# A transformer layer on eight cores: the second attended group moved from last to last but one, layernorms moved earlier, another start

**Trace summary.** The page is one execution under the profiler, slowest core; times in us unless marked ns, Lnnn a source line. Parts: engine busy times, 40 slices in busy tenths (PEclk is TensorE's granted clock), DMA queues, the critical chain, the costliest instruction groups (busy, mean ns, idle before and its releaser), DMA issues.

```text
span 662.4 us, 11401 instructions; the slowest of 8 cores (649.9 to 662.4 us)
## 1 busy us (share of the span) xinstructions
PE 617.8 (93%) x3784; PEld 298.9 (45%) x3784; DVE 321.3 (49%) x634; ACT 178.7 (27%) x312; POOL 95.8 (14%) x169
## 2 busy tenths in 40 slices
PE   5889999999699999999999999999959999999795
PEld 2434444444344555555444444444424455555442
DVE  4464355344426565556645354563613455455442
ACT  2222111111025454555001101100103545455200
POOL 4303012211202122000111012111200111000010
PEclk9789999999899999999999999999969999999899
DMA  9999936888617975900178129909962935300031
GB/s 185 208 193 228 210 92 188 169 179 196 195 20 149 221 202 144 151 10 1 39 246 177 49 63 257 190 22 282 181 91 33 222 98 128 96 1 1 1 118 73
DMA packets 48536, 87.92 MB, mean 133 GB/s; under 512 B 23888, under 2 KB 24032, under 8 KB 47456
## 3 DMA queue, kind: packets, MB, share of 16 engines
q0 software_dynamic: 24544, 69.29, 45.4%
q1 hardware_dynamic: 23936, 17.90, 12.9%
HBM read 87.70 MB, written 16.84 MB: 158 GB/s over the span
## 4 chain that ended last, share of the span: by engine, by line
PE 76%; DMA 12%; DVE 5%; issue 3%; ACT 2%; POOL 1%; DVEq 0%; SPq 0%; POOLq 0%; ACTq 0%
PE PS L796 34%; PE PS L819 18%; PE PS L840 7%; PE PS L852 4%; PE PS L827 4%; DMA Wv<-wv 4%; DMA XN<-xn_tm 3%; PE PS L887 2%; DMA Wqk<-x 2%; DMA out<-res 2%; PE PS L871 2%; DMA XF<-x 1%; PE PS L874 1%; PE PS L907 1%; DVE nmx L1059 1%
## 5 line engine op out<-in xcount | busy, mean ns | idle before, releaser
L796 PE MATMUL PS<-XN,Wgu 128*128 128x512 bf16 x896 | 199.8, 381 | 0.0
L796 PEld LDWEIGHTS PS<-XN,Wgu 128*128 128x128 bf16 x896 | 87.3, 98 | 102.0 <-issue 1.8
L1112 ACT ACTIVATE sil<-PS 128x512 bf16<-128x512 f32 x64 | 38.2, 597 | 267.4 <-PE PS L796 244.1
L819 PE MATMUL PS<-W,HT 128*128 128x512 bf16 x448 | 107.1, 382 | 3.3 <-DVE HT L1024 3.3
L1153 ACT ACTIVATE Pb<-PS,nmx 128x128 bf16<-128x128 f32 (+3 forms) x128 | 58.7, 525 | 74.6 <-DVE nmx L1059 74.6
L1040 DVE TENSOR_TENSOR res<-PS,res 128x512 f32<-128x512 f32 x64 | 43.0, 688 | 56.0 <-PE PS L819 26.4
L819 PEld LDWEIGHTS PS<-W,HT 128*128 128x128 bf16 x448 | 42.9, 98 | 51.3 <-issue 4.6
L1059 DVE TENSOR_REDUCE nmx<-PS 128x2 f32<-128x256 f32 (+1 forms) x64 | 51.0, 817 | 18.6 <-PE PS L874 18.6
L840 PE MATMUL PS<-XN,Wqk 128*128 128x512 bf16 x256 | 59.8, 379 | 0.0
L796 PE MATMUL PS<-XN,Wsh 128*128 128x512 bf16 (+1 forms) x224 | 54.3, 404 | 2.8 <-ACT XN L1093 2.8
L653 POOL TENSOR_TENSOR rs<-ve,mhalf 128x1 f32<-128x1 f32 x32 | 20.2, 632 | 241.3 <-DVE ve L939 241.3
(11 more groups left out here) (98 smaller groups left out, 559.8 us busy)
## 6 DMA issues: line engine op xcount, KB each, us to landing
res<-x POOLq DMA_DIRECT2D x32, 512.0 KB, 7.1
out<-res POOLq DMA_DIRECT2D x32, 512.0 KB, 4.7
XF<-x POOLq DMA_DIRECT2D x24, 512.0 KB, 6.9
Wqk<-wqk POOLq DMA_DIRECT2D x16, 512.0 KB, 5.8
G<-gates SPq DMA_DIRECT2D x7, 1024.0 KB, 10.8
Wgu<-wgu POOLq DMA_DIRECT2D x8, 512.0 KB, 16.7
Wv<-wv POOLq DMA_DIRECT2D x4, 1024.0 KB, 16.7
W<-w POOLq DMA_DIRECT2D x1, 2560.0 KB, 23.0
```

What stands on the lines that cost most here:

```text
L796: ins = t_.matmul(PS[:, b, t0:512], w[:, ci, c0:c0 + P], xn[:, ci, t0:512], start=(ci == 0), stop=(ci == CI - 1))
L819: ins = t_.matmul(PS[:, b, :], h_of(g, u)[:, P * t:P * (t + 1)], W3[:, k, cols], start=(k == 0), stop=(k == 9 and not attended))
L1112: s.activation(out=sil[:, i % NSIL, :], in_=PS[:, BANK[step], :], func=AF.Silu).then_inc(a_sil, 1)
```

**Starting point.**

| what | value |
|---|---|
| time, median of 3 executions | 662.64 us (661.38 to 694.91) |
| profiled execution, its own time | 663.92 us |
| its span on the slowest core | 662.4 us (cores 649.9 to 662.4 us) |
| TensorE matmul busy | 617.8 us (93%) |
| VectorE, ScalarE, GpSimd busy | 321.3, 178.7, 95.8 us (49%, 27%, 14%) |
| chain that ended last, by engine | PE 76%, DMA 12%, DVE 5%, issue 3%, ACT 2% |
| HBM | 87.70 MB read, 16.84 MB written, 158 GB/s over the span |

**Task.**

```python
xn = _layernorm(x, axis=-1)
x = x + attn(xn, w_in, b_in, w_out, b_out) + ffn(xn, w1, w2, w3, ws1, ws2, ws3, wr)

# attn: x is (4, 8192, 1024); 16 heads; in each segment of 2048 tokens every 4th token
xi = x.reshape(b, 4, 2048, c)[:, :, 0::4, :]        # 512 attended tokens a segment
q, k, v = split(xi @ w_in.T + b_in)
p = softmax(causal(q @ k.T / sqrt(64)));  o = (p @ v) @ w_out.T + b_out
# the other tokens get zero from attn

# ffn: all tokens
shared = silu(xf @ ws1) * (xf @ ws2) @ ws3           # inner size 256
gate   = softmax(xf @ wr), the best 6 of 8, renormed
h      = silu(xf @ w1[e]) * (xf @ w2[e])             # 8 experts, inner size 128, all computed
routed = sum_e gate[e] * h[e] @ w3[e]
```

**Modification.** The second segment's plain group (1, 3) and attended group (1, 0) change places: group 6 is attended and group 7 is plain and last. The layernorms of the group after it go into the attended group's head pairs in both segments. In the last plain group the down products of the attended group before it begin ahead of the output projection (`dh`), there are no layernorms, and the shared unit `s1` comes last. The loads of the attention weights for the second segment are split in two and stand after units 3 and 5 of group 5. The layernorms of tiles 8 to 13 (groups 2 and 3) stand some units earlier, and those of tiles 14 and 15 after units 0 and 2 of group 2. At the start, tile 3's transpose is copied by VectorE and not ScalarE, the half-wide unit products (`ugh`, `uuh`, on the first 256 tokens) are made for `s1` too, there are more warming matmuls, and tiles 4 and 5 are normed and transposed in another order.

```diff
-GROUPS = ((0, 1), (0, 2), (0, 3), (0, 0), (1, 1), (1, 2), (1, 3), (1, 0))
+GROUPS = ((0, 1), (0, 2), (0, 3), (0, 0), (1, 1), (1, 2), (1, 0), (1, 3))
-SEG_OF = {3: 0, 7: 1}
+SEG_OF = {3: 0, 6: 1}
+ATT = (3, 6)
...
 def head_pair(seg, hp, g):
...
-    with_ln = early and seg == 0
...
-    if with_ln:
+    if early:
         yield ("ln_stat", n)
...
-    if with_ln:
+    if early:
         yield ("ln_norm", n)
...
 def plain_group(g):
     after_att = g - 1 in SEG_OF
+    last = g == NG - 1
+    n = 4 * (g + 1)
...
-    yield from unit(g, "s1")
+    if last:
+        yield ("dh", n - 8, 0)
+    else:
+        yield from unit(g, "s1")
     yield ("gate", g)
     if after_att:
         yield ("ot", SEG_OF[g - 1], 7)
-    yield ("ln_stat", 4 * (g + 1))
-    for m in range(4 * (g - 1), 4 * g):
+    if last:
+        yield ("dh", n - 8, 1)
+    else:
+        yield ("ln_stat", n)
+    for m in range(n - 8, n - 4):
         if after_att:
             yield ("bo", m)
         yield from down(m)
         if m % 4 == 0:
-            yield ("ln_norm", 4 * (g + 1))
+            if not last:
+                yield ("ln_norm", n)
             yield ("gb", g)
-        if m % 4 == 2:
-            yield from ln(4 * (g + 1) + 1)
-    if g == 6:
-        yield ("w", "att1")
+        if m % 4 == 2 and not last:
+            yield from ln(n + 1)
     for e in range(E):
         yield from unit(g, e)
-        if e in (0, 2):
-            yield from ln(4 * (g + 1) + 2 + e // 2)
+        if e in (0, 2) and not last:
+            yield from ln(n + 2 + e // 2)
+        if g + 1 == ATT[1]:
+            if e == 3:
+                yield ("w", "att1")
+            elif e == 5:
+                yield ("w", "att1b")
         if e % 2 == 1:
             yield ("hg", g, e // 2)
+    if last:
+        yield from unit(g, "s1")
...
 def first_groups():
     yield ("w", "s0")
-    yield ("warm", 20)
+    yield ("warm", 26)
...
-    yield ("warm", 4)
+    yield ("warm", 6)
...
+    yield ("warm", 5)
     yield ("w", "e01")
     yield ("ugh", 0, "s0")
     yield ("uuh", 0, "s0")
...
     yield ("w", "e23")
+    yield ("ugh", 0, "s1")
+    yield ("uuh", 0, "s1")
     yield from unit(0, "s0")
     yield ("router", 0)
     yield ("ln_stat", 4)
     yield from unit(0, "s1")
+    yield ("ln_norm", 4)
+    yield ("ln_stat", 5)
     yield ("rank", 0)
-    yield ("ln_norm", 4)
+    yield ("ln_norm", 5)
     yield from unit(0, 0)
+    yield ("xt", 4)
     yield ("gate", 0)
     yield ("w", "e47")
-    yield ("xt", 4)
-    yield ("gb", 0)
-    yield ("ln_stat", 5)
-    yield ("ln_norm", 5)
     yield from unit(0, 1)
     yield ("xt", 5)
+    yield ("gb", 0)
...
     yield from unit(0, 5)
     yield ("hg", 0, 2)
+    yield ("ln_stat", 8)
+    yield ("ln_norm", 8)
     yield from unit(1, 1)
+    yield ("xt", 8)
     yield from unit(0, 6)
     yield ("w", "res")
+    yield from ln(9)
...
     yield from unit(1, 3)
-    yield from ln(8)
+    yield ("xt", 10)
...
     yield from down(2)
+    yield from ln(12)
     yield from unit(1, 6)
-    yield ("xt", 10)
-    yield from ln(11)
     yield from down(3)
     yield from unit(1, 7)
-    yield ("xt", 11)
+    yield from ln(13)
     yield ("hg", 1, 3)
...
 def third_group():
...
-        if e % 2 == 0:
-            yield ("ln_stat", 12 + e // 2)
+        if e in (0, 2):
+            yield ("ln_stat", 14 + e // 2)
...
 def steps():
     yield from first_groups()
     yield from third_group()
-    for g in (3, 7):
...
-    yield ("dh", 28, 0)
-    yield ("pt", 1, 7, 2)
...
+    for g in range(3, NG):
+        if g in SEG_OF:
+            yield ("router", g)
+            yield from unit(g, "s0")
+            yield from unit(g, "s1")
+            yield from attention(SEG_OF[g], g)
+        else:
+            yield from plain_group(g)
     for m in range(28, 32):
-        yield ("bo", m)
         yield from down(m)
...
+TR_DVE = 3
...
                         elif what == "att1":
                             load_wqk(8)
+                            load_wv(2)
+                        elif what == "att1b":
                             load_wqk(9)
-                            load_wv(2)
...
+                    elif st == "xt" and at[0] == TR_DVE:
+                        (n,) = at
+                        t = n % 4
+                        v.wait_ge(p_tr, TR_NO[n] + 1)
+                        v.tensor_copy(xn_of(n // 4)[:, :, P * t:P * (t + 1)], ps_bf16(BANK[step])).then_inc(v_tr, 1)
```

More of the change, by code:

```diff
@@ L198, in first_groups @@
     yield from unit(0, 2)
+    yield ("ln_stat", 7)
     yield ("xt", 6)
-    yield ("ln_stat", 7)
     yield ("ln_norm", 7)
+    yield ("w", "x8")
     yield from unit(0, 3)
@@ L204, in first_groups @@
     yield ("hg", 0, 0)
-    yield ("w", "x8")
     yield from unit(0, 4)
@@ L217, in first_groups @@
     yield ("hg", 0, 2)
+    yield ("ln_stat", 8)
+    yield ("ln_norm", 8)
     yield from unit(1, 1)
+    yield ("xt", 8)
     yield from unit(0, 6)
     yield ("w", "res")
+    yield from ln(9)
     yield from unit(1, 2)
+    yield ("xt", 9)
     yield ("hg", 1, 0)
@@ L224, in first_groups @@
     yield ("hg", 0, 3)
+    yield from ln(10)
     yield from unit(1, 3)
-    yield from ln(8)
+    yield ("xt", 10)
     yield ("hg", 1, 1)
     yield from down(0)
+    yield from ln(11)
     yield from unit(1, 4)
-    yield ("xt", 8)
-    yield from ln(9)
+    yield ("xt", 11)
     yield from down(1)
     yield from unit(1, 5)
-    yield ("xt", 9)
     yield ("hg", 1, 2)
-    yield from ln(10)
     yield from down(2)
+    yield from ln(12)
     yield from unit(1, 6)
-    yield ("xt", 10)
-    yield from ln(11)
     yield from down(3)
     yield from unit(1, 7)
-    yield ("xt", 11)
+    yield from ln(13)
     yield ("hg", 1, 3)
@@ L264, in third_group @@
             yield from down(5 + e // 2)
-        if e % 2 == 0:
-            yield ("ln_norm", 12 + e // 2)
-        else:
+        if e in (0, 2):
+            yield ("ln_norm", 14 + e // 2)
+        if e % 2 == 1:
             yield ("hg", g, e // 2)
@@ L315, with tr_copied @@
 NPE = len(TR_NO)
+TR_DVE = 3
+def tr_copied(n):
+    return TR_NO[n] + (1 if n < TR_DVE else 0)
 def banks():
@@ L531, in build_nc @@
         v_zero = sem("v_zero")
+        v_tr = sem("v_tr")
         v_rz = sem("v_rz")
@@ L746, in _ @@
                         ins.then_inc(p_tr, 1)
-                        free[b] = (a_tr, TR_NO[n] + 1)
+                        free[b] = (v_tr, 1) if n == TR_DVE else (a_tr, tr_copied(n))
                     elif st == "router":
@@ L751, in _ @@
                         if 4 * g < NPE:
-                            t_.wait_ge(a_tr, TR_NO[4 * g + 3] + 1)
+                            t_.wait_ge(a_tr, tr_copied(4 * g + 3))
                         else:
@@ L767, in _ @@
                         b = BANK[step]
-                        t_.wait_ge(d_sh[0], 16)
+                        k = ("s0", "s1").index(u)
+                        t_.wait_ge(d_sh[k], 16)
                         t_.wait_ge(a_tr, 2)
@@ L773, in _ @@
                         for ci in range(CI):
-                            t_.matmul(PS[:, b, 0:256], Wsh[:, 0, ci, c0:c0 + P], xn[:, ci, 0:256],
+                            t_.matmul(PS[:, b, 0:256], Wsh[:, k, ci, c0:c0 + P], xn[:, ci, 0:256],
                                       start=(ci == 0), stop=(ci == CI - 1))
@@ L780, in _ @@
                         half = (g, u) in HALF
+                        if g == 0:
+                            t_.wait_ge(v_tr, 1)
                         if 4 * g < NPE:
-                            t_.wait_ge(a_tr, TR_NO[4 * g + 3] + 1)
+                            t_.wait_ge(a_tr, tr_copied(4 * g + 3))
                         if u in ("s0", "s1"):
@@ L837, in _ @@
                         c0 = 0 if st == "q" else P
-                        xn = xn_of(3 + 4 * seg)
+                        xn = xn_of(ATT[seg])
                         for ci in range(CI):
@@ L1034, in _ @@
                         if m // 4 in SEG_OF:
-                            v.wait_ge(v_bo, m - 11 if m < 16 else m - 23)
+                            v.wait_ge(v_bo, m - 11 if m < 16 else m - 19)
                         else:
@@ L1088, in _ @@
                     st, *at = step
-                    if st == "xt":
+                    if st == "xt" and at[0] != TR_DVE:
                         (n,) = at
```

**Effect.** New time over old: 0.9845, so faster.

The changed kernel took 651.73 us (median of 4 executions, 651.30 to 652.13), against 661.4 to 662.6 us for the kernel before: a ratio of 0.9845, 95% interval 0.9821 to 0.9868. It is about 10 us (1.5%) faster where 22 us were forecast. Here and in the experiments, executions in which part of the chip showed a visibly lower clock than the rest are left out, so some kernels are given by two or three times.

What follows compares the result with a forecast made beforehand. TensorE bounds the kernel, busy 617.8 of 662.4 us, so only its waits and the slow matmuls behind them can be won. Gains of 25 us less 3 us for new waits: 662.6 - 22 = about 641 us, between 630 and 655 us.

Steps and rivals of the forecast that it cites:

- the class given 0.22: Whole kernel: the changed time lies within 2% of the time before, chance 0.22.
- The start: At the kernel's start: one TensorE wait of 3.15 us for a normed tile goes, counted as 3 us.
- The wait at group 3 with its slow matmuls: Before group 3's router: TensorE's 6.03 us wait for transposed tiles goes, with slow matmuls and router 7.9 us.
- The wait at the second attended group and the end: Group 7's router wait with slow matmuls, 9.9 us, and the final wait for gated units, 4 us, both go.
- New waits: 3 us given back, above all earlier norms of tiles 10 and 11 needing x behind W3's 2.5 MB load.
- The rival that was feared: Group 6 waits at V products for later attention weights, norms lengthen VectorE's chain; about 668 us, no separate chance given.

**Why the prediction was wrong.**

The change took 10 us off where 22 us were forecast. The direction and the range (630 to 655 us) held, the size did not: the most likely outcome, at 0.74, was over 2% faster, and 1.5% fell in the class given 0.22.

Put beside the stages of the two profiled executions (slowest core of each, 12.2 us apart), the forecast's terms come out so. The start: 3 us forecast, 5.2 measured. The wait at group 3 with its slow matmuls: 7.9 and 7.9. The wait at the second attended group and the end: 13.9 and 9.9. New waits: -3 and -10.7, which are 7.8 in groups 0 and 1, 1.4 in group 2 and 1.5 in group 4. The sum is 21.8 forecast and 12.3 measured, so the term for new waits explains 7.7 us of the difference and the exchange 4, less the 2.2 that the start brought more.

**The main cause of the gain is the exchange of the second attended group with a plain one.** With that part alone the kernel took 653.0 us, against 661.4 to 662.6 us before and 651.7 us with all parts. It removes TensorE's wait for the transposed tiles ahead of the second attended group (7.35 us before on the slowest core, 2.04 us after), and what stood open at the end: the gated units that the last down products waited 3.31 us for now have other work beside them, and 1.29 us is left. The prediction counted 9.9 us for the wait with its slow matmuls and 4 us for the end, 14 us together. The stages from the router of group 5 to the end show 10 us (11.7 less 1.8), and the part alone measured 7 to 10 us. The mechanism was right and the size too large. 2.04 us of the wait stayed, because the prediction read only the last link of the chain ahead of it, the transfer of 13.78 us (6.80 after), and put the links before it at nothing: the last tile's x, 10.45 us in loading behind a norm that waited for a store, held VectorE for 3.67 us. 1.29 us stayed at the end. The rest is argued and not shown: the slowest core's wait was taken for all, but that wait was 3.4 to 8.4 us by core, so some cores had only half as much to win.

**The main cause of the shortfall is the term for new waits, forecast at 3 us.** It was mis-sized, and its mechanism was not the one that acted. It expected the norms of tiles 10 and 11 to wait for x behind the load of W3. They didn't: on no core did VectorE sit idle for x in that stretch. What happened is a matter of distance, on tiles 8 to 11 alike. A norm placed behind a unit starts on VectorE only after that unit's product is multiplied, and for two of the tiles after a gate product too (tile 11's stands behind down products and their additions); then come statistics, a power on GpSimd and the scaling, 5.2 us in all for tile 8. The change put each transpose one unit (3.6 us) behind its norm. TensorE, which walks its list in order, stood 2.49, 1.26, 2.13 and 1.19 us at the four transposes, 7.1 us, and some 2 us more went in slow matmuls behind them; a wait of 1.5 us that stood there before went. With the four transposes put one unit or one pair of down products later, and nothing else changed, the kernel took 643.0 us, 8.7 us less than with the change as it was. That is most of the missing 11 us. The wait that had been expected shows only then: VectorE stood 0.8 to 4.7 us for the x of tile 10 on seven of eight cores, and TensorE up to 1.9 us on four. Until then the transposes' own waits had hidden it.

**The wait at group 3, the first attended group, forecast at 7.9 us, went as forecast** (6.03 us to none; the 32 matmuls behind it 8.55 to 7.08 us, the router 1.04 to 0.63 us). The last norm had moved up by four units, more than the two to three that were counted. But it was bought with those four waits, and with a fifth of 1.44 us in group 2, where a gate product now stands behind a norm: with the norms of tiles 8 to 15 back in the old order and the rest of the change kept, the kernel took 650.5 to 651.7 us in three of four executions (659.6 in the fourth), the same as with them moved. The prediction added the gain of moving the norms and did not read the price from the same rows: the norm's chain on VectorE and GpSimd could be summed from the trace of before and set against the length of one unit.

**The start, forecast at 3 us, gave 5.2 us where it acts and about 2 us at the end.** The router of group 1 came at 50.65 us and not at 55.81. The new start alone, on the kernel before, took 665.5 and 666.5 us, no gain: seven of eight cores spent 1.3 to 3.1 us again before the first down product, which waited for gates or for the load of W3; on the slowest core the gates' broadcast had not come earlier. Another 1.5 us went on every core in group 4, whose first product, after three more steps at the start, drew a PSUM bank still to be read; the prediction had nothing for that. It took the removal of one wait of TensorE for a gain at the end without asking whether the next wait's releaser would move too.

**The rival that was feared,** V products waiting for the later attention weights and a longer chain on VectorE in the attended group's head pairs, did not come: TensorE waited 1.1 us for V's weights in the profiled execution (3.0 us before, over both attentions), and the second attention took no longer than the first (125.8 us between routers, 126.4 us for the first).

**What to carry to other kernels.**

When a producer's step is moved up on one engine, move the consumer on an in-order engine only as far as the whole chain between them allows, counted from the instant at which the producer really starts, which is the end of what stands before it in its own list. A wait removed at one place and a new wait of the same size elsewhere leave no mark in the total; a ledger of stages between fixed points of the program shows both at once. And a wait is only won if whoever releases the next one moves as well. Where buffers are given out in turn by the order of the steps, a step added at one end shifts every turn behind it, so the waits for banks are worth a look far from the edit.

**What the runs showed of the hardware.**

A wait of TensorE sometimes cost more than its own length. Behind a stop of 7.35 us in the kernel before, 32 matmuls of 512 columns took 9.13 us, where 7.07 us is usual; the granted clock was 0.50 from 490 to 495 us, the lower of its two levels (1.2 GHz), and 1.00 (2.4 GHz) from 497 us on. Behind one of 2.13 us in the kernel after, 8 took 3.08 us in place of 1.89, and the granted clock was 0.50 from 91.1 to 93.7 us. Behind the stop of 2.49 us ahead of it 16 took 3.61 us, and behind that of 2.04 us at group 6 32 took 7.08 us, both at 1.00, so nothing was lost there; and on one of the eight cores nothing was lost behind the 2.13 us either. The mean granted clock of the slowest core was 0.974 before, 0.990 after and 0.994 with the transposes put later. The Trainium skill, page "TensorE: Matmul & The Clock Gate", Part 1, says that the array falls to 1.2 GHz when it idles and returns to 2.4 GHz when it is busy again. The trace agrees on the two levels: the chain's run of 128 matmuls takes 27.63 us (216 ns each, the granted clock at 1.00), and the slow ones at 0.50 stand behind stops; but not every stop shown here brought the fall.
